# A fused two-layer convolution kernel: the order of VectorE's moments chain, and the order of SyncE's halo and tap transfers

## The diff under test

VectorE runs the moments chain ahead of the second blurred channel's split instead of behind it. SyncE sends the next pair's first halo ahead of the taps of the second channel instead of behind them, and fetches it back ahead of the store instead of behind it.

```diff
@@ SyncE, body
                     if stream and ahead:
                         load_stream(2 * n + C + 3, k + 1, i * 2 + 3, 1)
                     if front and ahead:
+                        send_halo(n + 1, 0)
+                    if front and ahead:
                         load_taps(n + 1, i * 2 + 3, 1)
                         load_beyond_taps(n + 1, i * 2 + 3, 1)
-                        send_halo(n + 1, 0)
+                    if front and ahead:
+                        fetch_halo(n + 1, 0)
                     if back:
                         store(n - PAIRS, k - 1, i, 0)
                     if front and ahead:
-                        fetch_halo(n + 1, 0)
                         send_halo(n + 1, 1)
                         fetch_halo(n + 1, 1)
@@ VectorE, body
                         gather(b, i, 0, 1)
                         weigh(b, 2)
                         gather(b, i, 0, 2)
-                        split_blurred(b + 1)
                     if front:
                         moments_chain(n, i)
                     if back:
+                        split_blurred(b + 1)
                         weigh(b, 3)
                         gather(b, i, 0, 3)
```

## The program it belongs to

```python
# x: (16, 64, 256, 256) float32
x = x + _L0_conv_ref(_gn(x), w1, b1, w2, b2)   # pooled -> gelu -> sigmoid -> one 7x7 kernel per channel, depthwise, reflect pad
x = x + _L1_conv_ref(_gn(x))                   # edge map from all channels -> sigma per pixel -> 7-tap Gaussian in w, then in h
# _gn: per image, groups of two channels: (g - mean) / sqrt(var + 1e-5)
...
gx = _depthwise3x3(x, _SOBEL_X); gy = _depthwise3x3(x, _SOBEL_Y)
edge = (gx ** 2 + gy ** 2).mean(axis=1, keepdims=True)
edge = (edge - emin) / (emax + 1e-06)
g = jnp.exp(-offs ** 2 / (2.0 * sigma[..., None] ** 2)); g = g / g.sum(axis=-1, keepdims=True)
out = (_shift_stack(xp, W, axis=3) * g).sum(axis=-1)
out = (_shift_stack(op, H, axis=2) * g).sum(axis=-1)
```

## The kernel as it stood

| what | before |
|---|---|
| median of 3 runs | 13753.86 us (13744.25 to 13754.44) |
| profiled execution | 13766.94 us, span 13764.8 us |
| TensorE busy | 11583.2 us (84%) |
| VectorE busy | 11644.5 us (85%) |
| GpSimd busy | 9025.3 us (66%) |
| ScalarE busy | 5882.2 us (43%) |
| DMA queue's share of 16 engines | 60.5%, 2310.29 MB |
| granted TensorE clock, mean | 0.936 |

### One profiled run, no edit

The page is one execution under the profiler, slowest core; times in us unless marked ns, Lnnn a source line. Parts: engine busy times, 40 slices in busy tenths (PEclk is TensorE's granted clock), DMA queues, the critical chain, the costliest instruction groups (busy, mean ns, idle before and its releaser), DMA issues. The chain is left out here.

```text
span 13764.8 us, 261615 instructions
## 1 busy us (share of the span) xinstructions
PE 11583.2 (84%) x55136; PEld 9545.2 (69%) x55136; DVE 11644.5 (85%) x18775; ACT 5882.2 (43%) x10913; POOL 9025.3 (66%) x9767
## 2 busy tenths in 40 slices
PE   4779889797997979799797988979799797979955
PEld 3657767676776767677676776767677676767744
DVE  3249889797997979899797988979799797979978
ACT  2334444343443434444343444444344443444411
POOL 1127667576776757577575766767577675757766
PEclk8889999898998989999898999989899898989976
DMA  6556566566666666566666656666566666665600
GB/s 185 164 152 184 164 190 186 162 186 169 181 179 171 185 166 186 165 186 185 165 186 167 185 154 193 185 170 185 163 184 176 177 183 166 185 168 158 162 29 29
DMA packets 3172525, 2311.13 MB, mean 168 GB/s; under 512 B 136784, under 2 KB 2911952, under 8 KB 3172304
## 3 DMA queue, kind: packets, MB, share of 16 engines
q1 hardware_dynamic: 3172432, 2310.29, 60.5%
HBM read 2010.04 MB, written 427.66 MB: 177 GB/s over the span
## 5 line engine op out<-in xcount | busy, mean ns | idle before, releaser
L701 PE MATMUL ps_conv<-x_parts,taps 128*128 128x512 f32 x21504 | 5382.7, 406 | 615.7 <-ACT images L580 531.8
L701 PEld LDWEIGHTS ps_conv<-x_parts,taps 128*128 128x128 f32 x21504 | 4113.8, 193 | 1677.9 <-issue 547.0
L424 POOL TENSOR_TENSOR pair_sum<-images 128x512 f32 (+1 forms) x3072 | 3210.2, 1059 | 1609.6 <-DVE ps_b L829 1183.5
L428 POOL TENSOR_TENSOR pair_sum<-pair_sum,gauss 128x512 f32<-128x512 f32 x3072 | 3942.0, 1291 | 42.7
L688 PE MATMUL ps_edge<-y_parts,band 128*128 128x512 f32 x10400 | 2738.8, 411 | 442.7 <-issue 212.3
L676 PE MATMUL ps_blur<-b_parts,band 128*128 128x512 f32 x6144 | 2524.7, 411 | 358.2 <-DVE b_parts L833 342.9
L688 PEld LDWEIGHTS ps_edge<-y_parts,band 128*128 128x128 f32 x10400 | 1937.4, 194 | 884.5 <-issue 420.9
L829 DVE TENSOR_TENSOR ps_b<-ps_b,pair_sum 128x512 f32<-128x512 f32 x3072 | 2136.8, 696 | 228.9 <-POOL pair_sum L428 154.9
L844 DVE TENSOR_TENSOR ps_blur<-ps_blur,gauss 128x512 f32<-128x512 f32 x3072 | 2074.7, 689 | 193.3 <-PE ps_blur L678 192.4
L543 ACT ACTIVATE junk<-ps_conv,shift 128x512 f32<-128x512 f32 x1024 | 706.5, 690 | 3167.9 <-PE ps_conv L706 3167.1
L677 PE MATMUL ps_blur<-b_parts,band 128*128 128x256 f32 x6144 | 1765.3, 287 | 0.0
(11 more groups left out here) (124 smaller groups left out, 10715.9 us busy)
## 6 DMA issues: line engine op xcount, KB each, us to landing
taps<-tap_table SPq DMA_DIRECT2D x1024, 896.0 KB, 7.5
x_raw<-in_x SPq DMA_DIRECT2D x1024, 256.0 KB, 3.5
out<-result SPq DMA_DIRECT2D x1024, 256.0 KB, 2.9
halo<-halo_rows SPq DMA_DIRECT2D x1024, 170.0 KB
tap_beyond<-tap_table SPq DMA_DIRECT2D x576, 224.0 KB, 5.0
taps<-tap_beyond SPq DMA_DIRECT2D x1024, 126.0 KB
x_stream<-in_x SPq DMA_DIRECT2D x496, 256.0 KB, 3.5
seam<-in_x SPq DMA_DIRECT2D x496, 256.0 KB, 5.4
```

What stands on the lines that cost most here:

```text
L424: pool.tensor_tensor(pair_sum[:, d - 1], slot(i, u, -d), slot(i, u, d), ALU.add).then_inc(sums, 1)
L428: pool.tensor_tensor(pair_sum[:, d - 1], pair_sum[:, d - 1], gauss[:, d], ALU.mult).then_inc(weighted, 1)
L701: nc.tensor.matmul(ps_conv[:, u], taps[:, u, tp * K + d], x_parts[:, u, xp, :, d:d + W], start=(j == 0 and d == 0), stop=False)
```

## Expected

The prediction took VectorE to bound the loop of pairs. With 0 us for VectorE's order and -10 us for SyncE's, 13754 - 10 = 13744 us, with 13712 to 13780 us holding it 8 times in 10.

## On the chip

Change in run time: +2.6%.

The changed kernel takes 14105.32 us (median of 4 runs, 14103.02 to 14109.01) against 13749.06 us of the kernel before on the same chip: a ratio of 1.0264, with a 95% interval of 1.0249 to 1.028. It is 356 us slower.

What follows compares the result with a forecast made beforehand.

Steps and rivals of the forecast that it cites:

- On VectorE the change only permutes: VectorE in the loop of pairs: same work in the same stretch, next convolution comes when it came before; 0 us.
- ScalarE and GpSimd get their values about 0.68 us sooner: Values from VectorE's moments chain reach both engines sooner, but nothing shows VectorE waiting for them there; no gain.
- TensorE's vertical sums start at most some 0.2 us later: TensorE's sums after the later blurred split: the idle 0.89 us behind them takes up the delay; 0 us.
- SyncE's order gives 10 us: First halo sent some 1.7 us sooner, fetched perhaps 1 to 2 us sooner; most of TensorE's 16.9 us wait goes; -10 us.
- The rival: Second taps delay the halo fetch, TensorE's first convolutions wait 0.3 us longer: +144 us, 13898 us; slower by over 0.2%: 0.13.

## Afterwards

### Why the prediction was wrong

**The main cause.** VectorE has three small operations on the moments of a pair: minus_var (one number per partition), y_shift and y_bias (two each). When one of them starts under a GpSimd operation, it lasts until that operation has ended, and the new order of VectorE makes minus_var and y_bias meet GpSimd at a worse moment. Their means went from 684 and 647 ns to 1126 and 1060 ns. With y_shift the operations took 380.9 us more of VectorE, which is the engine that binds; the kernel became 356 us slower. VectorE's order alone took 14092.97 us against 13690.14 us, a ratio of 1.0292.

Two kinds of run show the wait. Giving the operations a PSUM tile as second input, so that none has two SBUF tensors or runs from SBUF to SBUF alone, brought the three to 207 to 209 ns with every order kept, and the changed kernel to 13237.93 us, 0.9665 of the kernel before (the clamp of the variance at zero was left out there). With the same inputs and SyncE's new order, VectorE's old order came to 0.9675, so the place of the chain makes no difference that can be told apart once the wait is gone. Taking GpSimd's weighing out of the way of minus_var in the changed kernel, with nothing of VectorE altered, brought minus_var to 235 ns and the kernel to a ratio of 1.0012.

In the runs that kept the operations as they were, the time followed the three operations' sum. With VectorE's order alone they took 372.4 us more and the kernel 402.8 us more; with SyncE's order alone 94.5 us less and 67.7 us less; with GpSimd's weighing moved in the changed kernel, 11.2 us and 16.9 us more than in the kernel before.

The Trainium skill has a rule for such waits in "SBUF — State Buffer", section "Who interferes with whom": VectorE and GpSimd share one pair of SBUF ports as an exclusive lock, taken by a VectorE instruction with two SBUF inputs against a GpSimd instruction that reads SBUF, and by the two-port modes that a tensor-scalar operation can enter; the one that comes second waits for the whole instruction. The traces agree: minus_var has two SBUF inputs, y_bias is a tensor-scalar operation from SBUF to SBUF, and in the passes read each ended 0.01 to 0.03 us after the GpSimd operation that was running. In which mode y_bias ran no row shows.

**On VectorE the change only permutes, so its term is 0.** This is the step that failed: VectorE took 380.9 us more. That VectorE binds was right, but the prediction took the 1.06 us between the end of the second blurred channel's split and VectorE's next weighing as work that can be put elsewhere at the same price. Most of that stretch is minus_var, 0.85 us for one number per partition, and 0.64 us of it (0.85 less the 0.21 us that it takes when GpSimd is idle) was waiting for GpSimd's weighing to end at 5324.64 us. A wait that ends at a fixed moment does not shrink when its operation starts sooner; it grows, and the split that used to run within it is pushed behind it. The prediction did not set the chain's rows beside GpSimd's row of the same moment.

**ScalarE and GpSimd get their values about 0.68 us sooner, which gains nothing.** Wrong in the size, and without effect on the sum. Counted from the same VectorE operation ahead of the chain, minus_var started 0.60 us sooner in the median pass, but y_shift started 1.79 us behind that operation in both kernels, because GpSimd set the end of minus_var.

**TensorE's vertical sums start at most some 0.2 us later, and its idle time takes that up.** Nearly right: they waited 0.34 us for the blurred split in the pass read, and over the span 527.0 us in 514 cases against 342.9 us in 79. TensorE still waited ahead of the next convolution, 644.7 us against 531.8 us, so its sums did not bind.

**SyncE's order gives 10 us.** Right in direction, too small. In the pass read the halo was sent 1.58 us sooner, where 1.7 us was forecast, and fetched 2.59 us sooner, where 1 to 2 us was. With SyncE's order alone the kernel took 13622.43 us against 13690.14 us, 67.7 us less. TensorE's waits of 16.9 us for the halo were gone, and VectorE's three small operations took 94.5 us less as well. The prediction counted only the first.

**The rival: the second taps push the fetch back, +144 us.** It did not happen: the fetch came sooner, and TensorE did not wait for the halo. The prediction gave a kernel slower by over 0.2% a chance of 0.13; it came out slower by another way, which the prediction did not have.

### What to carry to other kernels

Ask of every tiny operation that takes several times its shortest case what else ended when it ended; on VectorE, set it beside GpSimd's timeline. Where such operations have two SBUF inputs or run from SBUF to SBUF, moving them by half a microsecond can cost more than it saves; a PSUM operand took the wait away in both orders, while a gap in GpSimd's order freed only the operation that fell into it (minus_var, 235 ns) and left the next one waiting (y_bias, 1248 ns). A wait inside an instruction's duration counts as busy time, so a busy engine with no gaps can still have time to give back: here the PSUM operands and the halo's order together gave 3.3% of the kernel.

### What the runs showed of the hardware that was not expected

An operation of 128x1, minus_var, took from 0.208 us to 1.36 us within the kernel before; what differed was the moment at which it started against GpSimd's operations. Larger VectorE operations with one SBUF tensor and one PSUM tensor did not wait: the split of a normalized channel at 5329.95 us of the changed kernel took 0.74 us while GpSimd's 1.33 us operation from 5329.41 us ran. The runs do not part the two kinds of waiting operation, two SBUF inputs and tensor-scalar from SBUF to SBUF, by an edit of one alone. Whether a tensor-scalar operation on a single element waits was not seen, since GpSimd stood idle or had less than 0.1 us left when those came.
